# Two message-passing layers on a graph: more of layer 1's gate products made in layer 0, and a new deal of PSUM banks

## Chip, cores and metric

One core of one Trainium2 chip. The metric is device time in microseconds (us), from the first to the last instruction with what lies around them. TensorE multiplies, VectorE and ScalarE do elementwise work, GpSimd issues the gathers by index, SyncE issues the plain transfers. TensorE's products go to PSUM, which the kernel uses as eight banks of 512 float32 per partition.

## The reference, cut to what matters

2,500 nodes with 256 features, 80,000 edges sorted by destination, 64 attributes and one of 8 types per edge.

```python
# layer 0: relational convolution, W[r] = sum_b comp[r, b] * basis[b]
msg = H[src, etypes]                                   # H = x @ W[r]
x = _layernorm(x + segment_sum(msg, dst) + x @ loop_weight + bias_param)
# layer 1: gated messages
ei = concatenate([x[src], edge_attr], axis=-1)
core = maximum(ei @ W1 + b1, 0.0) @ W2 + b2
gate = sigmoid(ei @ Wg + bg)
out = segment_sum(gate * core, dst) + x
x = _layernorm(x + _layernorm(out) * gamma + beta)
```

`x @ W1[:256]` and `x @ Wg[:256]` are made once per node into a table, and the table's rows are gathered per edge. What stays to be made per edge in layer 1 is the product of the 64 attributes with `W1[256:]` and with `Wg[256:]` (the gate half), then the second product with `W2`. The gate's attribute product does not depend on layer 0, so it can be made at any time.

## The kernel before

**Tiling.** Edges come in 625 tiles of 128. Five tiles are a group (125 groups). In layer 1 two tiles are a step (313 steps), four groups or ten steps are a period (31 periods, and three steps over). `ten` is the number of a step in its period, 0 to 9.

**Layer 0.** Each group takes five gathers of x rows on GpSimd (L463), a ring of `RING0 = 5` groups deep: the gathers of group g wait until the sums of group g-5 were added (`x_used`). VectorE weighs a one-hot matrix (`whot`, L1076), TensorE multiplies it with the rows (L780), VectorE adds the result (`sumT`, L1087). In four of every five rounds of five groups a tile of 125 nodes is finished beside this (`mix_x`, `mix_sums`, `turn_x1`, `table`) and its row of the table written. Beside it runs the "spill": one unit per group of 256 edges, whose gate product is made ahead. A unit is a load of attributes (SyncE), a cast and a subtraction that split the numbers into a high and a low half (L1157, L1159), four products (L769, L770) into bank 3, a copy (L1154) and a store of 256 KB to DRAM (`z_dram`). The spill covers four steps of each period, `SPILLED = (2, 4, 7, 9)`, 31 x 4 = 124 units.

**Layer 1.** Every step k (a "tick") has this order on TensorE: transposes of the gathered rows of step k into the pre-activation bank (L905), the edge products of step k+1 (L887 for W1; L893 and L894 for the gate, left out for a spilled step), the second product of step k-1 (L919 to L921, twelve products). At tick 1 follow the sums of the last period (L859), at tick 3 their transposes (L869). ScalarE: `h_hi` (L644) after the transposes, the sigmoid (L653), then the bias as seed of banks 4 and 5 (L658). VectorE: the gate's sum (L1308, from PSUM or, for a spilled step, from `z_s`), the message of step k-2 (L1293), `h_lo` (L1315). At ticks 2, 4, 7 and 9 VectorE also splits a group's attributes (L1215, in two operations), at 0, 3, 5 and 8 makes one-hots (L1045), at 6 and 8 adds sums (L1284). From the thirteenth period on the output nodes are finished beside this: two changes of ScalarE's function table per period (L610, L653).

Banks of layer 1: 0 and 1 for the pre-activation, 2 and 3 for the gate, by turns. So the edge products of step u wait for `h_lo` of step u-2:

```python
if not (static(u) and u < 2):
    pe.wait_ge(lo_ready, u - 1)
    pe.wait_ge(pre_ready, u - 1)
```

## Time and profile before

| | |
|---|---|
| median of 3 runs | 1790.33 us (1788.42 to 1793.42) |
| the profiled execution's own time | 1794.09 us |
| its span, first to last instruction | 1792.3 us |
| TensorE busy | 1526.0 us, 85% |
| VectorE busy | 1317.5 us, 74% |
| GpSimd busy | 1233.5 us, 69% |
| ScalarE busy | 758.8 us, 42% |

A group of instructions is named by line, engine and operation. An operation's own duration is longer than its distance to the next one where the engine overlaps them, so distances of starts are read for throughput. "Idle before" is the engine's idle time just before the instruction, with what ended it.

### The profile page before, as it was taken

What the parts mean: (1) busy time and instruction counts of PE and PEld (TensorE: products, weight loads), DVE (VectorE), ACT (ScalarE), POOL (GpSimd) and SP (SyncE); (2) the same over time, 40 slices, a digit from 0 to 9 for tenths busy, and PEclk for the clock granted to TensorE, in tenths of its full rate; (3) what the DMA queues carried; (4) which work ended last, traced back from release to release, by engine and by line L of the source; (5) the groups of instructions that cost most, each with busy time, mean ns of one, the idle gap of its engine ahead of it and who ended that gap; (6) DMA issues with size and microseconds to landing.
All of it is one profiled execution on the core that took longest, in us unless ns stands there. A gap on an engine that the chain in (4) does not pass through costs nothing.

```text
span 1792.3 us, 39797 instructions
## 1 busy us (share of the span) xinstructions
PE 1526.0 (85%) x12004; PEld 1405.5 (78%) x12004; DVE 1317.5 (74%) x2875; ACT 758.8 (42%) x1307; POOL 1233.5 (69%) x1257
## 2 busy tenths in 40 slices
PE   4677677768758776777999999999999999999996
PEld 3666566667757766665999999999999999999995
DVE  7567566666666656654788878888888888888886
ACT  3000000000000000001666766667878787878785
POOL 7777777777777777772776666666666666666661
PEclk9788889888888889888999999999999999999998
DMA  6555555555555555554888888787888877777782
GB/s 187 150 167 168 162 167 171 164 161 169 171 155 172 167 158 162 164 161 141 253 263 243 246 249 242 244 248 236 243 244 242 243 242 237 235 237 239 238 241 57
DMA packets 191168, 360.08 MB, mean 201 GB/s; under 512 B 70209, under 2 KB 88590, under 8 KB 191090
## 3 DMA queue, kind: packets, MB, share of 16 engines
q0 software_dynamic: 80000, 245.84, 46.7%
q1 hardware_dynamic: 94664, 97.52, 17.5%
q10 hardware_dynamic: 16426, 15.82, 3.0%
q8 instruction: 32, 0.52, 0.1%
q14 instruction: 46, 0.38, 0.1%
HBM read 316.30 MB, written 42.75 MB: 200 GB/s over the span
## 4 chain that ended last, share of the span: by engine, by line
PE 35%; POOL 29%; issue 17%; DVE 10%; ACT 4%; DVEq 3%; DMA 2%; POOLq 0%; SPq 0%; ACTq 0%
POOL x_rows L463 28%; PE bank L919 5%; PE bank L921 5%; PE bank L920 5%; PE bank L887 5%; PE bank L905 5%; PE bank L859 3%; DVE msg L1293 2%; DVE h_lo L1315 2%; DVEq L1256 2%; PE bank L893 2%; PE bank L894 2%; DVE edge_r L1215 1%; ACT L653 1%; PE bank L780 1%
## 5 line engine op out<-in xcount | busy, mean ns | idle before, releaser
L478 POOL DMA_INDIRECT rows<-node_table,src_slot x625 | 609.4, 975 | 329.1 <-issue 160.1
L463 POOL DMA_INDIRECT x_rows<-in_x,src_slot x625 | 621.2, 994 | 193.3 <-issue 188.9
L780 PE MATMUL bank<-whot,x_rows 128*128 128x128 f32 x2500 | 384.4, 321 | 211.8 <-DMA x_rows<-in_x,src_slot 177.5
L780 PEld LDWEIGHTS bank<-whot,x_rows 128*128 128x128 f32 x2500 | 362.9, 232 | 230.1 <-issue 145.8
L919 PE MATMUL bank<-w_hi,h_hi 128*128 128x256 f32 x1250 | 348.9, 279 | 6.8 <-ACT bank L658 6.8
L921 PE MATMUL bank<-w_hi,h_lo 128*128 128x256 f32 x1250 | 347.2, 278 | 0.0
L920 PE MATMUL bank<-w_lo,h_hi 128*128 128x256 f32 x1250 | 346.8, 277 | 0.0
L644 ACT ACTIVATE h_hi<-bank 128x512 fp32r<-128x512 f32 x313 | 186.2, 595 | 158.8 <-PE bank L905 157.1
L919 PEld LDWEIGHTS bank<-w_hi,h_hi 128*128 128x128 f32 x1250 | 234.6, 188 | 10.0 <-issue 9.9
L1293 DVE TENSOR_TENSOR msg<-rows,bank 128x512 f32<-128x512 f32 x313 | 212.4, 679 | 39.7 <-PE bank L859 35.7
L1315 DVE SCALAR_TENSOR_TENSOR h_lo<-bank,h_hi 128x512 fp32r<-128x512 f32 x313 | 214.6, 686 | 36.6 <-ACT h_hi L644 34.1
L921 PEld LDWEIGHTS bank<-w_hi,h_lo 128*128 128x128 f32 x1250 | 234.7, 188 | 0.0
L920 PEld LDWEIGHTS bank<-w_lo,h_hi 128*128 128x128 f32 x1250 | 234.6, 188 | 0.0
L653 ACT ACTIVATE rows<-rows 128x512 f32<-128x512 f32 x313 | 196.4, 628 | 66.0 <-DVE rows L1308 65.7
L887 PE MATMUL bank<-edge_r,we_hi 128*128 128x256 f32 x626 | 191.1, 326 | 11.4 <-DVE h_lo L1315 6.9
L905 PE MATMUL bank<-ident,rows 128*128 128x128 f32 x1250 | 190.5, 274 | 6.0 <-DMA rows<-node_table,src_slot 6.0
L658 ACT ACTIVATE bank<-b_bc 128x512 f32<-128x512 f32 x313 | 186.7, 597 | 0.0
L1154 DVE COPY z_s<-bank 128x512 f32<-128x512 f32 x124 | 85.3, 688 | 106.1 <-PE bank L770 101.6
L887 PE MATMUL bank<-edge_r,we_lo 128*128 128x256 f32 x626 | 161.9, 282 | 0.0
L905 PEld LDWEIGHTS bank<-ident,rows 128*128 128x128 f32 x1250 | 142.3, 140 | 20.1 <-issue 12.8
L1087 DVE TENSOR_TENSOR sumT<-sumT,bank 128x256 f32 x125 | 52.7, 422 | 138.6 <-PE bank L780 112.3
L1308 DVE TENSOR_TENSOR rows<-bank,rows 128x512 f32<-128x512 f32 x189 | 129.9, 687 | 13.4 <-DMA rows<-node_table,src_slot 7.9
(107 smaller groups left out, 2253.6 us busy)
## 6 DMA issues: line engine op xcount, KB each, us to landing
edge_gates<-z_s SPq DMA_DIRECT2D x124, 256.0 KB, 2.6
z_s<-edge_gates SPq DMA_DIRECT2D x124, 256.0 KB
edge_f<-in_edge_T SPq DMA_DIRECT2D x125, 160.0 KB
x_rows<-in_x,src_slot POOLq DMA_INDIRECT x625
rows<-node_table,src_slot POOLq DMA_INDIRECT x625, 4.3
e_f<-in_edge_spilled_T SPq DMA_DIRECT2D x124, 64.0 KB
node_table<-table_s ACTq DMA_DIRECT2D x20, 250.0 KB
src_slot<-in_src SPq DMA_DIRECT2D x250, 2.5 KB, 4.0
```

Source lines behind the costliest of these rows:

```text
L463: pool.indirect_dma_start(out=x_rows[:, q * GROUP + j, :], out_offset=None, in_=x, in_offset=bass.IndirectOffsetOnAxis(ap=src_slot[:, q, j ...
L478: pool.indirect_dma_start(out=rows[:, at, :], out_offset=None, in_=h_table, in_offset=bass.IndirectOffsetOnAxis(ap=src_slot[:, four, j:j + ...
L653: act.activation(gates, gates, ACT.Sigmoid).then_inc(gate_ready, 1)
L658: act.activation(by_edge(4, u, ten), b2_bc[:, :].rearrange("p (o d) -> p o d", o=1).to_broadcast([P, width_of(u), D]), ACT.Copy).then_inc( ...
L780: last = pe.matmul(bank[5 + slot][:, c * NB * WIN:(c + 1) * NB * WIN], x_rows[:, q * GROUP + j, c * P:(c + 1) * P], whot[:, slot, j, :, :] ...
L887: last = pe.matmul(bank[ten % 2][:, c * 2 * P:(c * 2 + width) * P], part[:, c * P:(c + 1) * P], edges, start=(c == 0 and part is we_hi), s ...
L905: last = pe.matmul(bank[ten % 2][:, to:to + P], rows[:, at + j, c * P:(c + 1) * P], ident[:, :], is_transpose=True, start=False, stop=(j = ...
L919: pe.matmul(to, hi, w2_hi[:, c, :], start=False, stop=False, skip_group_check=True)
L920: pe.matmul(to, hi, w2_lo[:, c, :], start=False, stop=False, skip_group_check=True)
L921: last = pe.matmul(to, lo, w2_hi[:, c, :], start=False, stop=(c == C - 1), skip_group_check=True)
L1293: dve.tensor_tensor(msg[:, msg_slots(u, ten), :], rows[:, row_slots(u, ten)[1], D:2 * D], by_edge(4, u, ten), ALU.mult).then_inc(msg_ready, 1)
L1315: dve.scalar_tensor_tensor(out=h_lo[:, half, :, 0:wide], in0=pre_turned(u, ten), scalar=0.0, in1=h_hi[:, half, :, 0:wide].bitcast(F32), op ...
```

## The change

`SPILLED` becomes five steps of ten, every odd one, in all periods but the last: 30 x 5 = 150 units. `SPILL_UNITS` says at which group of a round of five they are made: two each at the first three, none at the last two. Their buffers `e0_f`, `e0_r`, `z0_s` become double, and the second unit's products go to bank 4. In layer 1 the gate (now only of even steps) has bank 3 alone, and the pre-activation goes through banks 0, 1 and 2 by the table `PRE_BANKS`; `last_use` finds for each step who used its bank last and waits for that one. `split_lo` splits a group in one operation. `hot1` moves in SBUF. The weights are split one group earlier.

```diff
-SPILLED = (2, 4, 7, 9)
+SPILLED = (1, 3, 5, 7, 9)
+SPILL_UNITS = ((0, 1), (2, 3), (4, 5), (), ())
+PRE_BANKS = (0, 1, 2, 0, 1, 2, 0, 1, 2, 1)
...
+        def spills_at(q, i, lag):
+            i, q = i + (q - lag) // RING0, (q - lag) % RING0
+            if static(i) and not 0 <= i < G // RING0:
+                return []
+            return [(PER_ROUND * i + r, r % 2, PER_ROUND // 2 * i + r // 2) for r in SPILL_UNITS[q]]
+
+        def banks_of(u, ten):
+            if static(u) and u >= PER * SPILLED_QUADS:
+                return ten % 2, 3 - ten % 2
+            return PRE_BANKS[ten], None if ten in SPILLED else 3
+
+        def last_use(u, ten, which):
+            b = banks_of(u, ten)[which]
+            for back in range(1, PER):
+                if static(u) and u < back:
+                    return None
+                if b in banks_of(u - back, (ten - back) % PER):
+                    return back, banks_of(u - back, (ten - back) % PER)[0] == b
...
             def spilled_gates(s, half):
...
-                    lhs = e0_r[:, j * P:(j + 1) * P]
-                    to = bank[3][:, j * D:(j + 1) * D]
+                    lhs = e0_r[:, half, j * P:(j + 1) * P]
+                    to = bank[3 + half][:, j * D:(j + 1) * D]
...
-                        pe.wait_ge(edge_split, 2 * (at[0] + 1))
-                    if not (static(u) and u < 2):
-                        pe.wait_ge(lo_ready, u - 1)
-                        pe.wait_ge(pre_ready, u - 1)
+                        pe.wait_ge(edge_split, at[0] + 1)
+                    mine = banks_of(u, ten)
+                    for which in range(1 if spilled(u, ten) else 2):
+                        if last := last_use(u, ten, which):
+                            pe.wait_ge(lo_ready if last[1] else pre_ready, u - last[0] + 1)
...
+                for s, half, turn in spills_at(q, i, 2):
                     dve.wait_ge(z0_ready, s + 1)
-                    if not (static(s) and s == 0):
-                        dve.wait_ge(z0_out, 16 * s)
-                    dve.tensor_copy(z0_s[:, :], bank[3][:, :]).then_inc(z0_kept, 1)
-                if (s := spill_at(g, 1)) is not None:
-                    dve.wait_ge(e0_in, 16 * (s + 1))
-                    dve.tensor_copy(e0_r[0:DE, :], e0_f[:, :]).then_inc(e0_hi, 1)
+                    if not (static(s) and s < 2):
+                        dve.wait_ge(z0_out[half], 16 * turn)
+                    dve.tensor_copy(z0_s[:, half, :], bank[3 + half][:, :]).then_inc(z0_kept, 1)
+                for s, half, turn in spills_at(q, i, 1):
+                    dve.wait_ge(e0_in[half], 16 * (turn + 1))
+                    if not (static(s) and s < 2):
+                        dve.wait_ge(z0_ready, s - 1)
+                    dve.tensor_copy(e0_r[0:DE, half, :], e0_f[:, half, :]).then_inc(e0_hi, 1)
...
-            def split_lo(g, q, half):
+            def split_lo(g, q):
...
-                dve.tensor_tensor(edge_r[DE:P, q, at], edge_f[:, q, at], edge_r[0:DE, q, at].bitcast(F32),
+                dve.tensor_tensor(edge_r[DE:P, q, :], edge_f[:, q, :], edge_r[0:DE, q, :].bitcast(F32),
                                   ALU.subtract).then_inc(edge_split, 1)
```

How it moves instructions, at three places. On TensorE in layer 1, the edge products of the odd step 3, at tick 2; before:

```order
L905 MATMUL bank0<-ident,rows 128x128
L887 MATMUL bank1<-edge_r,we_hi 128x256 [waits pre_ready,lo_ready]
L887 MATMUL bank1<-edge_r,we_lo 128x256
L887 MATMUL bank1<-edge_r,we_hi 128x256
L887 MATMUL bank1<-edge_r,we_lo 128x256
L893 MATMUL bank3<-we_hi,edge_r 128x256
L894 MATMUL bank3<-we_lo,edge_r 128x256
L893 MATMUL bank3<-we_hi,edge_r 128x256
L894 MATMUL bank3<-we_lo,edge_r 128x256
L919 MATMUL bank5<-w2_hi,h_hi 128x256 [waits core_seeded,lo_ready]
```

and of the change, the odd step 1 at tick 0:

```order
L936 MATMUL bank0<-ident,rows 128x128
L912 REGISTER_ALU
L918 MATMUL bank1<-edge_r,we_hi 128x256 [waits lo_ready]
L918 MATMUL bank1<-edge_r,we_lo 128x256
L918 MATMUL bank1<-edge_r,we_hi 128x256
L918 MATMUL bank1<-edge_r,we_lo 128x256
L950 MATMUL bank5<-w2_hi,h_hi 128x256 [waits core_seeded,lo_ready]
```

An odd step has no gate products left on TensorE and no wait for the gate's bank; even steps have theirs, in bank 3. On VectorE in layer 0, between the sum of one group and the type one-hot of the next; before, the same at every group:

```order
L1087 TENSOR_TENSOR sumT0<-sumT0,bank6 128x8x32
L1154 COPY z0_s<-bank3 128x512 [waits z0_out,z0_ready]
L1157 CAST e0_r<-e0_f 64x256 [waits e0_in]
L1159 TENSOR_TENSOR e0_r<-e0_f,e0_r 64x256 [waits e0_hi]
L1054 TENSOR_TENSOR type_hot<-typ_f,iota 128x40
```

and of the change, at the third group of a round:

```order
L1118 TENSOR_TENSOR sumT0<-sumT0,bank5 128x8x32
L1184 COPY z0_s<-bank3 128x512 [waits z0_out0,z0_ready]
L1184 COPY z0_s<-bank4 128x512 [waits z0_out1,z0_ready]
L1189 CAST e0_r<-e0_f 64x256 [waits z0_ready,e0_in0]
L1191 TENSOR_TENSOR e0_r<-e0_f,e0_r 64x256 [waits e0_hi]
L1189 CAST e0_r<-e0_f 64x256 [waits z0_ready,e0_in1]
L1191 TENSOR_TENSOR e0_r<-e0_f,e0_r 64x256 [waits e0_hi]
L1085 TENSOR_TENSOR type_hot<-typ_f,iota 128x40
```

Counting from the first group of a round as 0, the two copies stand at groups 2, 3 and 4, the two splits at 1, 2 and 3, and at group 0 there is nothing. On VectorE in layer 1, the split of a group's attributes after `h_lo`; before and after:

```order
L1315 SCALAR_TENSOR_TENSOR h_lo<-bank0,h_hi 128x512 [waits hi_ready]
L1213 ISA
L1215 TENSOR_TENSOR edge_r<-edge_f,edge_r 64x320 [waits edge_hi] x2
L1306 REGISTER_ALU [waits row_in7,row_in6]
L1308 TENSOR_TENSOR rows<-bank3,rows 128x2x256 [waits z_ready]
```

```order
L1344 SCALAR_TENSOR_TENSOR h_lo<-bank1,h_hi 128x512 [waits hi_ready]
L1246 TENSOR_TENSOR edge_r<-edge_f,edge_r 64x640 [waits edge_hi]
```

It stands at the same place, in one operation of 640 elements per partition.

## Rows read from the trace of the kernel before

**Rows 1.** The page, part 2: slices of the span, and part 4: the chain

```profile
POOL 7777777777777777772776666666666666666661
...
PE 35%; POOL 29%; issue 17%; DVE 10%; ACT 4%; DVEq 3%; DMA 2%; POOLq 0%; SPq 0%; ACTq 0%
```

**Rows 2.** Stretches: layer 0, layer 1 without and with finishing nodes

```profile
core 0: us, PE busy (x) PEld busy (x) DVE busy (x) ACT busy (x) POOL busy (x), PEclk, DMA share, GB/s
10.00:818.00 808.00, 592.94 (x3571) 532.14 (x3572) 505.00 (x1240) 45.67 (x79) 618.48 (x623) 0.87 0.56 165
862.00:1250.00 388.00, 383.62 (x3544) 363.35 (x3543) 321.66 (x615) 265.38 (x473) 266.64 (x274) 1.00 0.82 249
1250.00:1750.00 500.00, 490.40 (x4501) 461.36 (x4500) 439.30 (x908) 402.48 (x689) 326.33 (x335) 1.00 0.80 240
```

**Rows 3.** GpSimd's gathers of layer 0, 50 to 780 us, and its waits

```profile
L463 POOL DMA_INDIRECT x_rows<-in_x,src_slot x564: 942/946/1586, 49.9 to 779.6; - x188
...
POOL x_rows L463 <- issue: 170.6, 560, 0.3
POOL x_rows L463 <- DVEq L1092: 1.2, 4, 0.3
```

**Rows 4.** Groups by line, 50 to 780 us (busy, mean ns, idle before)

```profile
L1154 DVE COPY z_s<-bank 128x512 f32<-128x512 f32 x112 | 77.1, 688 | 96.5 <-PE bank L770 92.0 <-DMA edge_gates<-z_s 4.3
...
L1159 DVE TENSOR_TENSOR e_r<-e_f,e_r 64x256 fp32r<-64x256 f32 x112 | 47.1, 421 | 3.9
...
L1157 DVE CAST e_r<-e_f 64x256 fp32r<-64x256 f32 x112 | 34.0, 304 | 7.5 <-DMA e_f<-in_edge_spilled_T 7.2
```

**Rows 5.** One copy per period, its first and last start, two stretches

```profile
L636 ACT ACTIVATE sum_rows<-bank x13: 377/378/379, 888.0 to 1236.4; 128x256 f32<-128x256 f32 x13
...
L636 ACT ACTIVATE sum_rows<-bank x16: 377/377/378, 1295.9 to 1743.0; 128x256 f32<-128x256 f32 x16
```

**Rows 6.** Timeline of TensorE: start, us, operation

```profile
1606.50 0.60 PE L905 MATMUL bank<-ident,rows 128*128 128x128 f32 x4
1606.85 0.37 PE L887 MATMUL bank<-edge_r,we_hi 128*128 128x256 f32 x1
...
1607.42 0.28 PE L893 MATMUL bank<-we_hi,edge_r 128*128 128x256 f32 x1
...
1607.89 0.28 PE L919 MATMUL bank<-w_hi,h_hi 128*128 128x256 f32 x1
...
1609.30 0.60 PE L905 MATMUL bank<-ident,rows 128*128 128x128 f32 x4
...
1611.74 0.60 PE L905 MATMUL bank<-ident,rows 128*128 128x128 f32 x4
1612.60 0.38 PE L887 MATMUL bank<-edge_r,we_hi 128*128 128x256 f32 x1 [0.27 <-DVE h_lo L1315]
```

**Rows 7.** Timeline of VectorE in the same stretch

```profile
1605.49 0.69 DVE L1315 SCALAR_TENSOR_TENSOR h_lo<-bank,h_hi 128x512 fp32r<-128x512 f32 x1 [0.24 <-ACT h_hi L644]
...
1609.01 0.68 DVE L1315 SCALAR_TENSOR_TENSOR h_lo<-bank,h_hi 128x512 fp32r<-128x512 f32 x1
1609.72 0.91 DVE L1215 TENSOR_TENSOR edge_r<-edge_f,edge_r 64x320 fp32r<-64x320 f32 x2
...
1611.87 0.68 DVE L1315 SCALAR_TENSOR_TENSOR h_lo<-bank,h_hi 128x512 fp32r<-128x512 f32 x1
...
1614.39 0.68 DVE L1315 SCALAR_TENSOR_TENSOR h_lo<-bank,h_hi 128x512 fp32r<-128x512 f32 x1
```

**Rows 8.** Timeline of all engines, ten steps' seam with finishing nodes

```profile
1589.84 0.68 DVE L1315 SCALAR_TENSOR_TENSOR h_lo<-bank,h_hi 128x512 fp32r<-128x512 f32 x1
...
1591.96 1.28 ACT L610 ACT_TABLE_LOAD   x1 [0.75 <-DVE f_mv L1223]
...
1593.53 0.60 ACT L644 ACTIVATE h_hi<-bank 128x512 fp32r<-128x512 f32 x1
...
1596.98 0.36 PE L919 MATMUL bank<-w_hi,h_hi 128*128 128x256 f32 x1 [0.29 <-ACT bank L658]
```

More of the change, by code:

```diff
@@ L44, in build @@
     KB = C * NB
-    SPILLS = len(SPILLED) * QUADS
-    assert SPILLS == G - 1
+    PER_ROUND = sum(len(unit) for unit in SPILL_UNITS)
+    SPILLS = PER_ROUND * (G // RING0)
+    SPILLED_QUADS = SPILLS // len(SPILLED)
+    assert SPILLED_QUADS * len(SPILLED) == SPILLS and SPILLED_QUADS == QUADS - 1 and PER_ROUND % 2 == 0
     assert G % QUAD == 1 and NT * NODE_TILE == N and 2 * DE == P and KB == 8
@@ L320, in spilled @@
         def spilled(u, ten):
-            return ten in SPILLED and not (static(u) and u >= PER * QUADS)
-        def spill_at(g, lag):
-            return None if static(g) and not 0 <= g - lag < SPILLS else g - lag
+            return ten in SPILLED and not (static(u) and u >= PER * SPILLED_QUADS)
+        def spills_at(q, i, lag):
[14 more added lines that the diff above has]
+                    return back, banks_of(u - back, (ten - back) % PER)[0] == b
         def width_of(u):
@@ L346, in pre_turned @@
         def pre_turned(u, ten):
-            return bank[ten % 2][:, :].rearrange("p (c e) -> p c e", c=C)[:, :, 0:width_of(u) * P]
+            return bank[banks_of(u, ten)[0]][:, :].rearrange("p (c e) -> p c e", c=C)[:, :, 0:width_of(u) * P]
         def by_edge(first, u, ten):
-            return bank[first + ten % 2][:, 0:width_of(u) * D].rearrange("p (j d) -> p j d", d=D)
+            return bank[first][:, 0:width_of(u) * D].rearrange("p (j d) -> p j d", d=D)
         def settle(eng):
@@ L375, in load_src0, with load_spilled @@
                 sp.dma_start(src_slot[:, q, :], src[g, :, :]).then_inc(src0_in[q], 16)
-            def load_spilled(s):
-                if static(s) and s == 0:
+            def load_spilled(s, half):
+                if static(s) and s < 2:
                     sp.wait_ge(floats_ready, 2)
@@ L392, in load0 @@
                     load_src0(q, g, i)
-                if (s := spill_at(g, RING0 + 2)) is not None:
-                    store_gates(s)
-                if (s := spill_at(g, RING0)) is not None:
-                    load_spilled(s)
+                for s, half, _ in spills_at(q, i, RING0 + 2):
+                    store_gates(s, half)
+                for s, half, _ in spills_at(q, i, RING0):
+                    load_spilled(s, half)
             for g in range(2 * RING0):
@@ L402, in _ @@
                     load0(q, RING0 * i + q, i)
-            for g in range(G, SPILLS + RING0 + 2):
+            for g in range(G, G + RING0 + 2):
                 load0(g % RING0, g, g // RING0)
@@ L432, in _ @@
                 if four == 0:
-                    sp.wait_ge(z0_out, 16 * SPILLS)
+                    for half in range(2):
+                        sp.wait_ge(z0_out[half], 16 * (SPILLS // 2))
                     sp.wait_ge(xb_out, 16 * NT)
                 load_gates(four, 0)
+            load_gates(QUAD, 0)
             with sp.Fori(1, NT + 1) as it:
@@ L444, in _ @@
                     load_gates(four, it)
+                load_gates(QUAD, it)
+            for four in range(QUAD):
+                load_edges(four, QUADS - 1)
             load_edges(0, QUADS)
@@ L757, in table, with spilled_gates @@
                 last.then_inc(table_mm, 1)
-            def spilled_gates(s):
+            def spilled_gates(s, half):
                 if static(s) and s == 0:
@@ L802, in time @@
                 def time(u, i):
-                    if (s := spill_at(PERIOD * i + u, 2)) is not None:
-                        spilled_gates(s)
+                    for s, half, _ in spills_at(u % RING0, PERIOD // RING0 * i + u // RING0, 2):
+                        spilled_gates(s, half)
                     if at := group0_at(u, i):
@@ L819, in alone @@
                 def alone(q, g, i):
-                    if (s := spill_at(g, 2)) is not None:
-                        spilled_gates(s)
+                    for s, half, _ in spills_at(q, i, 2):
+                        spilled_gates(s, half)
                     group(q, g, i)
@@ L886, in edge_products @@
                         for part in (we_hi, we_lo):
-                            last = pe.matmul(bank[ten % 2][:, c * 2 * P:(c * 2 + width) * P],
+                            last = pe.matmul(bank[mine[0]][:, c * 2 * P:(c * 2 + width) * P],
                                              part[:, c * P:(c + 1) * P], edges,
@@ L891, in edge_products @@
                         lhs = pair[:, (at + j) * P:(at + j + 1) * P]
-                        to = bank[2 + ten % 2][:, j * D:(j + 1) * D]
+                        to = bank[mine[1]][:, j * D:(j + 1) * D]
                         pe.matmul(to, lhs, we_hi[:, D:2 * D], start=True, stop=False)
@@ L904, in turn_rows @@
                             to = (c * 2 + j) * P
-                            last = pe.matmul(bank[ten % 2][:, to:to + P], rows[:, at + j, c * P:(c + 1) * P],
+                            last = pe.matmul(bank[banks_of(u, ten)[0]][:, to:to + P], rows[:, at + j, c * P:(c + 1) * P],
                                              ident[:, :], is_transpose=True, start=False,
@@ L1130, in group @@
                         settle(dve)
-                        spill(g)
+                        spill(q, i)
                     def whole(n):
@@ L1140, in layer0 @@
                     rounds(dve, RING0, group)
-                    spill(G)
                     dve.wait_ge(sum0_added, G * windows)
```

58 lines of the change are left out of this document (27 added, 31 removed).

## Prediction

> **What bounds the kernel now.** I read the page's slices first and look for the seam: GpSimd at seven tenths for the first half and six for the second [rows 1]. The chain that ended last gives TensorE 35% and GpSimd 29% of the span [rows 1]: two stages with two bounds. The stretches say which. In 10 to 818 us TensorE is busy 592.9 of 808 us and VectorE 505.0, in 862 to 1250 us TensorE is busy 383.6 of 388 [rows 2]. From 1250 us on, where the output nodes are finished too, it is 490.4 of 500, and VectorE 439.3 [rows 2].
>
> In layer 0 the bound is GpSimd's issue. 564 gathers begin between 49.9 and 779.6 us, one each 1.296 us (729.7 / 563), a median of 0.946 us plus 170.6 / 560 = 0.30 us of issue; in all of it GpSimd waited for VectorE 1.2 us and for nothing else [rows 3]. Five gathers are 6.48 us per group. TensorE and VectorE follow, with time to spare.
>
> In layer 1 the bound is a loop of TensorE, VectorE and ScalarE, and a busy share of 99% hides its waits. The copy of the sums comes once per period: (1236.4 - 888.0) / 12 = 29.03 us, and with the finishing of nodes (1743.0 - 1295.9) / 15 = 29.81 us [rows 5]. Inside a period the starts of TensorE show what a step costs [rows 6]. The gate products go from 1607.42 to 1607.89, 0.47 us for four of them; their durations of 0.28 us each overlap and would give more than double. The step from 1606.50 takes 2.80 us with them, so 2.33 without. And one wait stands out: transposes at 1611.74, next products only at 1612.60, where 1606.50 to 1606.85 shows 0.35 to be enough. These 0.51 us ended with VectorE's `h_lo`, started at 1611.87 [rows 7]: the edge products of step 0 need the bank of step 8. VectorE is behind there: its `h_lo` start at 1605.49, 1609.01, 1611.87 and 1614.39, that is 3.52, 2.86 and 2.52 us apart, on average more than TensorE's steps of 2.33 and 2.80.
>
> In periods that finish nodes there is a second wait. `h_lo` of step 1 at 1589.84 leads to a table load at 1591.96, this to `h_hi` at 1593.53, and, over the second table load, to the seed for which the second product waits until 1596.98 [rows 8]. From there TensorE goes to step 6, whose `h_lo` at 1605.49 waited for ScalarE [rows 7], and VectorE goes without a wait from there to step 1 of the next period. This loop, 29.8 us long, sets the period.
>
> **Layer 1, the gate products.** One more step of ten loses its four: 0.47 us per period of TensorE. Without finishing they are on the path, since TensorE is the bound but for the waits. With finishing, of the steps between the seed's wait and step 6's `h_lo`, step 5 is newly spilled and step 4 no longer; step 4's products run while TensorE would wait for the seed, step 5's were on the loop: again 0.47.
>
> **The waits.** With three banks the products of step u+1 need `h_lo` three steps back, except where the table reuses a bank after two: step 9 after 7, step 1 after 9. (Step 0 now follows 6.) So the wait of 0.51 us at tick 9 goes; the second product there needs `h_lo` of step 8 only after 0.35 + 0.57 us more. What is late next: at tick 8, `h_lo` of step 7 starts 2.51 us after step 7's transposes (1609.01 - 1606.50), is usable some 0.75 later, at 3.26, and TensorE wants it at 2.80 + 0.35 = 3.15, a wait of 0.1. At tick 0, `h_lo` of step 9 comes at 2.51 + 2.86 + 2.52 - 0.09 = 7.80, usable at 8.55; TensorE wants it at 2.80 + 2.33 + 0.1 + 2.80 + 0.35 = 8.38, a wait of 0.2. Together 0.3 us against 0.51: 0.2 us gained. Bounds: nothing gained if VectorE's lateness comes back in full as these two waits, 0.5 if they vanish.
>
> **The split in one operation.** The pair lasts 0.91 us [rows 7]. The trace has no 64x640 subtraction; 512 elements take 0.688 and 256 take 0.421 [rows 4], so 640 by the same slope about 0.82. This saves 0.09 us four times per period on VectorE, and two of them (steps 7 and 9) lie on the loop with the table loads: 0.2. Where no nodes are finished, it is in the 0.2 of the waits already.
>
> So both kinds of period lose 0.47 + 0.2 = 0.67 us. Bounds: 0.2 (TensorE's products go and VectorE or ScalarE keeps the pace, gaining by its splits only) to 1.2. Thirty periods: 30 x 0.67 = 20.1 us. The last full period makes all its gates itself: 4 x 0.47 = 1.9 us more on TensorE, less the two waits that they cover, 0.51 us and about as much behind the seed: 0.9 back. Layer 1: **-19.2 us** (-5 to -36).
>
> SyncE reloads one unit more per period. They wait for gate sums that VectorE has done at that tick, before the split that SyncE waited for anyway; GpSimd is busy 326.3 of 500 us there [rows 2], so its supply keeps.
>
> **Layer 0.** 26 units more (150 for 124). On VectorE each is 0.688 + 0.304 + 0.421 = 1.41 us [rows 4], 37 us in all; on TensorE four products. I cost them at nothing on the path, for GpSimd covers them: only a release of x rows more than four groups late, 4 x 6.48 = 26 us, would reach it. Per round VectorE has 6 x 1.41 = 8.5 instead of 7.1 us, of 32.4 us, and it waited 92.0 us for the spill's products alone [rows 4]. Two units in three groups and none in the first also keeps the spill away from the slot behind the node products. What they can do is slow the gathers: the mean gather, 1.296 - 0.305 = 0.991 us, is 0.045 above its median of 0.946 [rows 3], 25 us over 564. If all of that came from the 112 units there, a unit would cost 0.23 us and 26 of them 5.9; by share of VectorE's work (1.41 of 505.0 / 125 = 4.04 us per group, 35%) 2.1. I take **+2**, between 0 and 6.
>
> Ordered by the Trainium skill ("SBUF — State Buffer", SBUF: two separate sides), a VectorE copy from SBUF to SBUF in its two-port mode locks GpSimd out for the whole instruction, and descriptors of its gathers can't be written meanwhile. It speaks against this change, since each unit brings such a copy. By this rule and the cast's 0.304 us the 26 units would cost 7.9 us in place of 2, and the time would be 1779. The trace agrees only in part: 112 casts so blocked would explain 34 us, more than the 25 us that all excess amounts to.
>
> **Seam of the layers.** The last spill is one group earlier and its products leave TensorE's queue there, four of 0.28 us and a copy of 0.69 less, while the groups before it are heavier by a unit, 1.4 us. I take 0, with 1.5 to either side.
>
> **Sum.** -19.2 + 2 = -17.2 us. On the profiled execution 1794.1 - 17.2 = 1776.9; that execution stands 3.8 us (0.2%) above the median, so against the median 1790.3 - 17.2 = **1773 us**.
>
> **Rivals.**
> *VectorE and ScalarE keep the pace* (chance 0.17). TensorE's time saved comes back as waits for `h_lo` or the seed. For it: VectorE's pace of 3.52 and 2.86 at steps 6 to 8, and the loop through two table loads. Against: half of the periods have no table loads. 30 x 0.2 to 0.35 minus 2 gives 1782 to 1786.
> *The waits vanish* (0.12). VectorE's free time after the sums of tick 1 suffices to the end of a period: 30 x 1.0 to 1.2 minus 2 gives 1756 to 1762.
> *The spill sets layer 0's pace* (0.10), slower. Three heavy groups in a row leave VectorE, whose queue holds the copies in order before the next `whot`, later at each round; at an accumulated 26 us the gathers stop for `x_used`. Then each unit's 1.41 us is on the path, +37 us: 1790 - 19 + 37 = 1808. It decides once a round of VectorE and its waits is over 32.4 us. Against: GpSimd's 1.2 us of waiting.
> *It doesn't do what it says, or the parts cancel* (0.08): the gate halves leave TensorE, but the gathers pay 6 us or more and layer 1 gains by the low bound: 1785 to 1795.
> The forecast has 0.53, with 1764 to 1781 as its own range.
>
> **Numbers.** A change under 0.3% (5.4 us) can't be told from none here. Faster by more: the forecast, vanished waits and most of the first rival, 0.81; within 0.3%: 0.10; slower: 0.09. The range 1759 to 1788 leaves out the slower cases and the ends.
>
> **What would show it.** In the changed profile the copy of the sums should come each 28.4 us without finishing and 29.1 with it, waits of edge products should stand at steps 9 and 1, the wait behind the seed should stay, and gathers of layer 0 should be 1.296 to 1.305 us apart with no wait for VectorE. It is wrong if the periods keep 29.5 us or more, or the gathers of layer 0 lie more than 1.31 us apart.

## The result, and the profile after

Timed in turn on one chip, the changed kernel takes 1778.23 us (median of 7 executions, 1772.20 to 1783.69), the kernel before 1790.39 us (7, 1787.32 to 1793.42). The ratio is 0.9923 (95% interval 0.9908 to 0.9938): by it 13.8 us faster, between 11.1 and 16.5 (the two medians as they stand differ by 12.2). The forecast was 17.2 us and 1773 us, with 1759 to 1788 as its range. The profiled execution took 1774.13 us, with a span of 1772.3 us, 20.0 less than before's. Part of these 20.0 us is the choice of executions: the changed kernel's profiled one lies 4.1 us under its median, before's (1794.09) 3.7 above.

The stretches of the changed kernel (to be read beside [rows 2]):

```profile
10.00:818.00 808.00, 585.47 (x3667) 524.66 (x3668) 536.74 (x1317) 45.71 (x79) 619.09 (x621) 0.89 0.59 175
862.00:1250.00 388.00, 386.68 (x3580) 367.02 (x3579) 327.74 (x580) 278.88 (x487) 274.95 (x279) 1.00 0.85 263
1250.00:1750.00 500.00, 494.81 (x4554) 466.58 (x4556) 444.14 (x860) 408.95 (x702) 330.00 (x335) 1.00 0.80 245
```

VectorE has 31.7 us more to do in layer 0 (536.74 for 505.00) and GpSimd is as busy as it was. In layer 1 all engines are a little busier, for nearly the same work comes faster. The copy of the sums, once per period, in the two stretches (beside [rows 5]):

```profile
L667 ACT ACTIVATE sum_rows<-bank x13: 381/382/383, 888.7 to 1228.5; 128x256 f32<-128x256 f32 x13
...
L667 ACT ACTIVATE sum_rows<-bank x16: 373/379/383, 1286.6 to 1723.1; 128x256 f32<-128x256 f32 x16
```

(1228.5 - 888.7) / 12 = 28.32 us without finishing, 0.71 less than before; (1723.1 - 1286.6) / 15 = 29.10 with it, 0.71 less. Forecast were 28.4 and 29.1. TensorE's timeline over ticks 7 to 0 of one period (beside [rows 6]; L936 are the transposes that open a tick, L918 the first edge product):

```profile
1589.42 0.60 PE L936 MATMUL bank<-ident,rows 128*128 128x128 f32 x4
1589.77 0.37 PE L918 MATMUL bank<-edge_r,we_hi 128*128 128x256 f32 x1
...
1592.22 0.60 PE L936 MATMUL bank<-ident,rows 128*128 128x128 f32 x4
...
1592.66 0.38 PE L918 MATMUL bank<-edge_r,we_hi 128*128 128x256 f32 x1
...
1594.59 0.60 PE L936 MATMUL bank<-ident,rows 128*128 128x128 f32 x4
...
1594.94 0.37 PE L918 MATMUL bank<-edge_r,we_hi 128*128 128x256 f32 x1
...
1597.39 0.60 PE L936 MATMUL bank<-ident,rows 128*128 128x128 f32 x4
1597.95 0.38 PE L918 MATMUL bank<-edge_r,we_hi 128*128 128x256 f32 x1
```

From transposes to the first edge product are 0.35 us where nothing waits (1589.42, 1594.59), 0.44 at tick 8 and 0.56 at tick 0. The wait of 0.51 us at tick 9 is gone and 0.2 us at tick 0 have come in its place, as forecast. The 0.1 us at tick 8 are not new, as the forecast took them to be. The kernel before, whose transposes of that tick start at 1609.30 [rows 6], has them too:

```profile
1609.75 0.38 PE L887 MATMUL bank<-edge_r,we_hi 128*128 128x256 f32 x1
```

The same holds over all periods. The medians from transposes to edge products are 0.42 to 0.44 us at tick 8 in both kernels; at tick 9 they are 0.85 before and 0.35 changed, at tick 0 0.35 before and 0.56 changed. The waits so fell by 0.3 us per period. TensorE's lists of waits, 900 to 1700 us, before and then changed, show that the wait behind the seed of the second product stays:

```profile
PE bank L887 <- DVE h_lo L1315: 6.4, 24, 0.3
PE bank L919 <- ACT bank L658: 4.7, 16, 0.3
```

```profile
PE bank L950 <- ACT bank L689: 5.5, 17, 0.4
```

The split of a group's low halves is one operation, at 0.82 us as estimated (VectorE's timeline, beside [rows 7]):

```profile
1597.21 0.68 DVE L1344 SCALAR_TENSOR_TENSOR h_lo<-bank,h_hi 128x512 fp32r<-128x512 f32 x1
1597.93 0.82 DVE L1246 TENSOR_TENSOR edge_r<-edge_f,edge_r 64x640 fp32r<-64x640 f32 x1
```

Layer 0: the gathers of 50 to 780 us and what GpSimd waited for (beside [rows 3]), then VectorE's operations there (beside [rows 4]):

```profile
L494 POOL DMA_INDIRECT x_rows<-in_x,src_slot x562: 942/946/1597, 50.0 to 779.6; - x188
...
POOL x_rows L494 <- issue: 170.0, 558, 0.3
POOL x_rows L494 <- DVEq L1123: 1.2, 4, 0.3
```

```profile
L1107 DVE TENSOR_TENSOR whot<-hot,comp_e 128x640 f32<-128x640 f32 x111 | 91.7, 826 | 4.5 <-DVE hot L1076 0.2
L1184 DVE COPY z_s<-bank 128x512 f32<-128x512 f32 x134 | 86.3, 683 | 25.7 <-PE bank L801 20.8 <-DMA edge_gates<-z_s 4.4
L1191 DVE TENSOR_TENSOR e_r<-e_f,e_r 64x256 fp32r<-64x256 f32 x136 | 57.3, 421 | 4.7
```

The gathers come 729.6 / 561 = 1.301 us apart, 0.004 more than before, and still nothing on VectorE holds GpSimd's queue. VectorE waits 20.8 us for the spilled products where it waited 92.0: time in which it stood idle took up the added work. What layer 0 loses all the same comes another way, shown below.

### The profile page after: what moved, and what is told of

It reads as the page before. It is cut to its first block, busy times and chain, and to the rows that moved or that the text cites. A ratio compares the mean times of both kernels' runs of the same rounds, so it can differ in the third digit from the quotient of the medians.

```text
span 1772.3 us, 40026 instructions
## 1 busy us (share of the span) xinstructions
PE 1502.3 (85%) x12004; PEld 1384.6 (78%) x12004; DVE 1340.1 (76%) x2828; ACT 763.7 (43%) x1307; POOL 1243.9 (70%) x1257
## 4 chain that ended last, share of the span: by engine, by line
PE 38%; POOL 30%; issue 16%; DVE 8%; DMA 4%; ACT 3%; DVEq 1%; POOLq 0%; SPq 0%; ACTq 0%
POOL x_rows L494 29%; PE bank L950 6%; PE bank L952 6%; PE bank L918 6%; PE bank L951 6%; PE bank L936 5%; DMA x_rows<-in_x,src_slot 2%; PE bank L889 2%; PE bank L811 2%; DVE msg L1322 2%; PE bank L925 1%; PE bank L924 1%; DVE edge_r L1246 1%; DVE h_lo L1344 1%; ACT L684 1%
## 5 line engine op out<-in xcount | busy, mean ns | idle before, releaser
L509 POOL DMA_INDIRECT rows<-node_table,src_slot x625 | 616.1, 986 | 299.3 <-issue 174.8
L811 PE MATMUL bank<-whot,x_rows 128*128 128x128 f32 x2500 | 370.6, 314 | 224.2 <-DMA x_rows<-in_x,src_slot 193.0
L811 PEld LDWEIGHTS bank<-whot,x_rows 128*128 128x128 f32 x2500 | 351.9, 226 | 253.3 <-issue 173.8
L936 PE MATMUL bank<-ident,rows 128*128 128x128 f32 x1250 | 190.6, 275 | 9.5 <-DMA rows<-node_table,src_slot 9.5
L918 PE MATMUL bank<-edge_r,we_hi 128*128 128x256 f32 x626 | 191.1, 326 | 1.7 <-DVE edge_r L1246 1.7
L918 PE MATMUL bank<-edge_r,we_lo 128*128 128x256 f32 x626 | 161.8, 281 | 0.0
L936 PEld LDWEIGHTS bank<-ident,rows 128*128 128x128 f32 x1250 | 142.3, 140 | 23.5 <-issue 12.8
L566 ACT ACTIVATE std<-mv,eps 125x1 f32<-125x1 f32 x20 | 5.9, 295 | 296.1 <-DVE mv L1212 296.1
L918 PEld LDWEIGHTS bank<-edge_r,we_hi 128*128 128x128 f32 x626 | 119.3, 191 | 9.8 <-DVE h_lo L1344 5.1
```

The costliest lines, as they stand in the source:

```text
L509: pool.indirect_dma_start(out=rows[:, at, :], out_offset=None, in_=h_table, in_offset=bass.IndirectOffsetOnAxis(ap=src_slot[:, four, j:j + ...
L811: last = pe.matmul(bank[5 + slot][:, c * NB * WIN:(c + 1) * NB * WIN], x_rows[:, q * GROUP + j, c * P:(c + 1) * P], whot[:, slot, j, :, :] ...
L918: last = pe.matmul(bank[mine[0]][:, c * 2 * P:(c * 2 + width) * P], part[:, c * P:(c + 1) * P], edges, start=(c == 0 and part is we_hi), s ...
L936: last = pe.matmul(bank[banks_of(u, ten)[0]][:, to:to + P], rows[:, at + j, c * P:(c + 1) * P], ident[:, :], is_transpose=True, start=Fals ...
```

## Where the time went, by stage

Three points cut the span: the start of the last x gather, the start of the first gather of the table's rows (between them lies the seam of the layers), and the first copy of the sums. Layer 0 has the same program in five profiled kernels with the new steps (the changed one, `e1`, `e2`, `e4` and `e10`), and before's in three with the old steps (before, once more before, and `e8`). Means over these:

| | old steps (3) | new steps (5) | forecast |
|---|---|---|---|
| last x gather starts | 818.2 (817.1 to 819.5) | 821.9 (820.1 to 824.1) | +2 |
| from there to the first row gather | 29.9 (28.6 to 31.3) | 28.1 (27.2 to 29.4) | 0 |
| first copy of the sums | 889.8 (888.0 to 891.5) | 891.4 (888.7 to 893.0) | +2 |

Layer 0 lost 3.7 us and the seam gave 1.8 back by the means, though the seam's two ranges overlap. From the first copy to the end are 904.3 us before (1792.3 - 888.0) and 883.6 changed (1772.3 - 888.7): -20.7, against a forecast of -19.2. The pieces: twelve distances of 0.71 each are 8.5, fifteen with finishing are 10.5, the two between the stretches 1.4, the rest 0.3. One of the twelve stands out: the changed kernel's first distance is 29.28 us, its other eleven 28.15 to 28.40 with a mean of 28.23, which is 0.80 less than before. In seven other kernels with the same steps and banks the twelve have means of 28.25 to 28.30 (`e10`: 28.36). At the end 1.2 us are given back: the last two distances are 29.45 and 29.61 us, where before had 29.81 and 29.47.

## The experiments

Twelve kernels in three batches, each with the kernel before on the same chip. "Periods" are without and with finishing. The kernel before took 1793.96, 1792.05 and 1795.16 us in the three batches, so ratios compare and times do so only roughly. All but `e8` and `before_again` are the changed kernel with an edit.

| | time, us | ratio to before | last x gather | periods |
|---|---|---|---|---|
| before | 1790.39 | 1 | 817.1 | 29.03, 29.81 |
| changed | 1778.23 | 0.9923 (0.9908 to 0.9938) | 820.1 | 28.32, 29.10 |
| e1_split_halves | 1781.40 | 0.9928 (0.9911 to 0.9945) | 823.4 | 28.32, 29.22 |
| e2_two_banks | 1786.45 | 0.9959 (0.9947 to 0.9971) | 824.1 | 28.71, 29.31 |
| e3_units_spread | 1778.08 | 0.9902 (0.9887 to 0.9918) | 822.0 | 28.30, 29.09 |
| e4_no_table_loads | 1764.74 | 0.9841 (0.9826 to 0.9856) | 820.8 | 28.25, 28.55 |
| e6_subtract_twice | 1776.23 | 0.9905 (0.9882 to 0.9928) | 817.9 | 28.25, 29.10 |
| e8_three_banks_old_steps | 1855.59 | 1.0342 (1.0317 to 1.0367) | 819.5 | 31.00, 31.79 |
| e10_variances_and_reload_early | 1792.14 | 0.9991 (0.9977 to 1.0004) | 821.3 | 28.36, 29.77 |
| e11_whot_in_two | 1765.32 | 0.9841 (0.9820 to 0.9863) | 811.1 | 28.25, 29.09 |
| e12_whot_in_four | 1764.47 | 0.9824 (0.9811 to 0.9838) | 807.1 | 28.27, 29.10 |
| e15_two_and_root_table_early | 1763.03 | 0.9824 (0.9802 to 0.9845) | 809.4 | 28.27, 29.07 |
| e17_units_not_split | 1766.50 | 0.9844 (0.9829 to 0.9858) | 805.9 | 28.30, 29.20 |

### The parts of layer 1's gain

**The split in two operations again** (`e1_split_halves`).

```diff
-dve.tensor_tensor(edge_r[DE:P, q, :], ...
+for half in range(2):
+    dve.tensor_tensor(edge_r[DE:P, q, at], ...
```

> The change with one part undone: a group's low halves are split in two operations of 320 again. By my theory (the loop over VectorE and two table loads sets the periods that finish nodes) VectorE is 0.09 us later per split, two of them on the loop: these 17 periods go from 29.1 to 29.3 us, the others stay at 28.2 to 28.3, in all +3 to +4 us. Rival (the split lies beside other work everywhere): both kinds of period unchanged, 0 us.

Measured: 28.32 and 29.22 us. With finishing it is 0.12 more, about 2 us of the whole (15 x 0.12). Without finishing the two means agree only by the changed kernel's first distance of 29.28 us. The medians of the twelve are 28.33 here and 28.20 to 28.29 in the nine other kernels that have the three banks, the new steps and the split in one operation, so some 0.1 us goes there too: the loop with the table loads isn't the only place where the split counts. In time the two kernels can't be told apart (0.9928 and 0.9923).

**Two banks instead of three** (`e2_two_banks`). With every other step spilled only one gate bank is used, so this is also the new steps with before's banks.

```diff
-PRE_BANKS = (0, 1, 2, 0, 1, 2, 0, 1, 2, 1)
+PRE_BANKS = (0, 1, 0, 1, 0, 1, 0, 1, 0, 1)
```

> The change with the third pre-activation bank taken away (banks 0 and 1 by turns, the gate still alone in bank 3). By my theory the edge products of step 0 wait again for h_lo of step 8, 0.45 us at tick 9, and the 0.2 us before step 1's products go: +0.25 us per period, 28.4 to 28.5 without finishing, some +5 to +8 us in all. Rival (alternate spilled steps alone gave the waits back, the third bank is worth nothing): unchanged within 2 us.

Measured: 28.71 and 29.31 us, ratio 0.9959. Waits for `h_lo` are back (900 to 1240 us):

```profile
PE bank L918 <- DVE h_lo L1344: 1.9, 10, 0.2
```

The list has only idle time of the engine. The starts show two waits in a period without finishing: from transposes to edge products are 0.78 us at tick 9 and 0.56 at tick 1 (medians), where 0.35 are enough. By the periods the third bank is worth 0.39 and 0.21 us; the fewer gate products with the split 0.32 and 0.50.

**The banks with the old steps** (`e8_three_banks_old_steps`: before, with the new deal of banks and `SPILLED = (2, 4, 7, 9)`).

> The kernel before with the banks part alone: three banks for the pre-activation and one for the gate, but the old set of spilled steps (none of the 26 added units of layer 0, and the gate products of those steps stay on TensorE in layer 1). By the prediction's terms: the 26 steps fewer were 0.47 us of the period (1.7 of 2 gate products in it), so this kernel should hold a period of about 28.6 to 28.8 us without finishing if the waits are what the banks take away, and up to 29.1 if the third bank is worth nothing without the fewer steps. Theory 'the banks are the larger part': most of the 0.7 us per period comes with them (28.5). Theory 'the products are the larger part': 28.9 or more. In layer 0 no unit is added, so the last row gather starts at 817 to 818 us as in the kernel before; if it starts at 820 or later, layer 0's loss in the changed kernel was not the units'. Time 1776 to 1788 us.

Measured: 31.0 and 31.8 us, 3.4% slower than before. No expectation came near. TensorE's waits from 900 to 1240 us, and the longest kind in its timeline and VectorE's:

```profile
PE bank L904 <- DVE rows L1325: 21.7, 21, 1.9
```

```profile
1128.51 0.60 PE L922 MATMUL bank<-ident,rows 128*128 128x128 f32 x4
...
1130.86 0.39 PE L904 MATMUL bank<-edge_r,we_hi 128*128 128x256 f32 x1 [1.75 <-DVE rows L1325]
```

```profile
1129.19 0.89 DVE L1232 TENSOR_TENSOR edge_r<-edge_f,edge_r 64x320 fp32r<-64x320 f32 x2
1130.11 0.69 DVE L1325 TENSOR_TENSOR rows<-bank,rows 128x512 f32<-128x512 f32 x1
```

Old steps 0 and 1, and 5 and 6, both make their gate on TensorE. With one gate bank the second of a pair waits until VectorE has added the first one's gate, which here stands behind the split of the low halves: two waits per period, 21.7 us in 21. So the change's parts aren't additive: the new deal of banks costs 2.0 us of a period net with the old steps. With every other step TensorE waits for no gate sum (`e2` and the changed kernel have no such row), and only the single gate bank frees the third one for the pre-activation.

### The loop through the table loads

**No root and no table loads** (`e4_no_table_loads`; the standard deviations are left out).

```diff
-act.activation(f_std[0:T, halves, :], f_mv[0:T, halves, 1:2], ACT.Sqrt,
+act.activation(f_std[0:T, halves, :], f_mv[0:T, halves, 1:2], ACT.Identity,
```

> The change with the square root of the output nodes' deviation in layer 1 left out (the value is passed on as it is), so that ScalarE never changes its function table there; the output is not the reference's. By my theory the loop through the two table loads sets the finishing periods: they fall from 29.1 to 28.2 to 28.5 us, the wait behind the seed at tick 3 goes, -10 to -15 us. Rival (VectorE's pace sets them): they stay at 29.0 or above, less than 3 us gained.

Measured: 28.25 and 28.55 us, ratio 0.9841. Without the loads a finishing period costs 0.3 us over a plain one in place of 0.8: the loop that the prediction read from [rows 8] sets these periods in the changed kernel.

**Both loads out of the way** (`e10_variances_and_reload_early`).

```diff
+act.activation(warm[0:T, :], eps[0:T, 0:1], ACT.Sigmoid)     # behind the root
...
-if (m := beat_at(k, beat, PER + 1)) is not None:
+if (m := beat_at(k, beat, PER)) is not None:
     variance_of_sums(m)
```

> The changed kernel with the finishing loop's two table loads moved out of the wait: both variance steps at the first tick of their beat in place of the second, and a small sigmoid right behind the root, so that the table comes back before the seed of the gate asks for it. Theory 'the loop through the two table loads sets the finishing periods' (run without the root and its loads: 28.55 in place of 29.1 us per finishing period): finishing periods of 28.4 to 28.7 us, the others as they are (28.3), time 1764 to 1772 us. Theory 'the root's own latency is the loop, wherever it stands': 29.1 stays, 1778 us. Rival on the other side: ScalarE's queue stands at the root or the new wait before it, what is queued behind (keep copy, high halves) comes late and the finishing periods grow to 29.3 us or more.

Measured: 29.77 us with finishing, 0.7 worse, and the whole gain of the change is gone. The rival named there came true (ScalarE, 1500 to 1531 us):

```profile
1524.45 0.63 ACT L689 ACTIVATE rows<-rows 128x512 f32<-128x512 f32 x1 [1.89 <-DVE rows L1342]
...
1526.33 1.28 ACT L643 ACT_TABLE_LOAD   x1
1527.62 0.29 ACT L643 ACTIVATE f_std<-f_mv,eps 125x2 f32<-125x2 f32 x1
1527.93 1.28 ACT L647 ACT_TABLE_LOAD   x1
1529.23 0.20 ACT L647 ACTIVATE warm<-eps 125x1 f32<-125x1 f32 x1
1529.34 0.58 ACT L680 ACTIVATE h_hi<-bank 128x512 fp32r<-128x512 f32 x1
```

Both loads now stand ahead of `h_hi`, on which VectorE's `h_lo` and the second product depend, and the gate sum for which ScalarE waits 1.89 us is queued on VectorE behind the moved variance operations.

**The root's load alone early** (`e15_two_and_root_table_early`, on top of the two operations below).

```diff
+act.activation(warm[0:T, :], eps[0:T, 0:1], ACT.Sqrt)     # ahead of the wait
 if halves.start == 0:
     act.wait_ge(fvar_ready[0], beat + 1)
```

> The changed kernel with the product of the one-hot factors in two operations, and in layer 1 a small square root of a constant ahead of ScalarE's wait for the variance, so that its table is loaded while the variance is still being made (0.75 us of that wait stand ahead of the 1.28 us load now). The table load comes up to 0.75 us earlier in each finishing period; the second load stays. Theory 'the loop through the two loads is what finishing costs' (0.55 us of a period went when the root and both loads were left out): finishing periods of 28.5 to 28.7 us in place of 29.1, time 1755 to 1760 us. Theory 'the second load alone sets it', since it stands behind the high halves and ahead of the gate: finishing periods stay at 29.0 to 29.1 and the time at 1764 to 1766 us. Layer 0 as with two operations: last row gather at 811 us.

Measured: 29.07 us with finishing, nothing gained. The load starts 0.57 us earlier relative to the sums, but `h_hi` then waits for TensorE, and the second load follows where it did:

```profile
1478.22 1.28 ACT L641 ACT_TABLE_LOAD   x1
1479.51 0.20 ACT L641 ACTIVATE warm<-eps 125x1 f32<-125x1 f32 x1
...
1480.34 0.60 ACT L680 ACTIVATE h_hi<-bank 128x512 fp32r<-128x512 f32 x1 [0.44 <-PE bank L941]
...
1481.23 1.28 ACT L689 ACT_TABLE_LOAD   x1
```

Taking the root's load out of the wait gains nothing. That leaves, for the 0.55 us that `e4` gained, the second load, between the high halves and the gate; this is by elimination, for no run moved the second load alone.

### Layer 0

**Units one per group** (`e3_units_spread`).

```diff
-SPILL_UNITS = ((0, 1), (2, 3), (4, 5), (), ())
+SPILL_UNITS = ((0,), (1,), (2,), (3,), (4, 5))
```

> The change with its 150 units laid over all five groups of a round (1, 1, 1, 1, 2) instead of two each in the first three. If GpSimd's issue alone sets layer 0, the x gathers stay 1.300 us apart and the time is the same within 2 us. Rival one: three heavy groups crowd VectorE and slow the gathers, then they come 0.005 us closer and the time falls 3 us or more. Rival two: the empty group behind the node products was worth something, then PE or VectorE is late and it is slower by 2 us or more.

Measured: last x gather at 822.0, seam 29.0 us, ratio 0.9902. Where the units stand made no difference to the gathers.

**Each subtraction twice** (`e6_subtract_twice`: 150 more operations of 0.42 us between the cast and the subtraction).

> The changed kernel, with each spill unit's subtraction of layer 0 (0.42 us on VectorE, two operands out of SBUF) done a second time into a scratch tile, 150 times in all. It reads what one such operation costs the chain of row gathers, which sets layer 0's pace. Theory 'held to the end of the operation': a gather whose point some 0.13 us after its start falls inside the operation ends 0.82 us after the operation's end, and one operation of length D costs D*D / (2 * 1.30 us) on average: 0.07 us if the two subtractions act apart, 0.07 + 0.20 us if they act as one of 0.84 us. So the last row gather starts 10 us later than in the changed kernel (822 us there), 30 us if back to back. Theory 'share of the excess', by which the prediction priced a unit (the excess over the floor spread over all VectorE work): +6 us. Theory 'the gathers' time is not VectorE's doing, the 3 to 5 us that layer 0 lost came from run to run': no change, 820 to 824 us. The Trainium skill, 'SBUF - State Buffer', section 'SBUF: two separate sides', names copies of one input for the lock; if only those held the gathers, this addition would do nothing. Layer 1 as in the changed kernel, 28.3 and 29.1 us per period.

Measured: last x gather at 817.9 us. Neither +6 nor +10; the other way round if anything. What the gathers wait for, below, resolves it.

**The split left out** (`e17_units_not_split`).

```diff
+if not (static(s) and s < 2):
+    dve.sem_inc(e0_hi, 1)
+    dve.sem_inc(e0_split, 1)
+    continue
 dve.tensor_copy(e0_r[0:DE, half, :], e0_f[:, half, :]).then_inc(e0_hi, 1)
```

> The changed kernel with VectorE's two split operations (cast 0.30 us, subtraction 0.42 us) left out of 148 of the 150 spill units of layer 0; TensorE's products, the copies and the transfers stay, the factors of the spilled products are then those of the first two units, so the output is wrong. Doing the subtraction twice moved the start of the last row gather not at all (817.9 us against 820.1), which this turns round. Theory 'VectorE's unit work costs the gathers what its overlap with them says': 0.10 us for each unit, the last gather starts 15 us earlier, at 803 to 808 us. Theory 'what the prediction priced' (0.08 us for each unit): 808 to 811 us. Theory 'the split of a unit costs the gathers nothing, only the long product of the one-hot factors does' (two halves of it gave 9 to 11 us): 817 to 821 us.

Measured: 805.9 us, 16.0 earlier than the mean of 821.9, 0.11 us for each of 148 units. Left out, the split gives what its theory said; with its subtraction doubled, it costs nothing.

**The product of the one-hot factors in two operations, and in four** (`e11_whot_in_two`, `e12_whot_in_four`).

```diff
+for part in [slice(0, 2), slice(2, 4)]:
     dve.tensor_tensor(
-        whot[:, slot, :, :, :],
+        whot[:, slot, :, part, :],
```

> The changed kernel with layer 0's product of the two one-hot factors (0.83 us on VectorE, two operands out of SBUF, 128 times) made in two operations of half the bases each. Theory 'held to the end of the operation': a gather is held for what is left of the operation in which its point falls, so 0.827 us costs 0.26 us on average and two of 0.45 us cost 2 * 0.08 us: 0.10 to 0.13 us less in each of some 125 groups, and the last row gather starts 9 to 16 us earlier (806 to 813 us), if the lock is let go between the two. Theory 'one stretch of work, however it is cut': the lock goes on over the two, which together are 0.07 us longer: the last gather starts at 822 to 828 us. Theory 'share of the excess': the same VectorE work and a little more, 822 to 824 us. Layer 1 unchanged.

> The changed kernel with layer 0's product of the one-hot factors made in four operations of one basis each (about 0.27 us, 128 groups) in place of one of 0.83 us; two operations brought the last row gather from 820 to 811 us and the time to 1765 us. Theory 'a gather is held for what is left of the operation in which its point falls': four of 0.27 us cost 0.11 us for each group against 0.16 us with two and 0.26 us with one, so another 3 to 6 us: last gather at 805 to 808 us, time 1760 to 1763 us. Theory 'one pass of work between the two, whatever its length': no more than two operations gave, 811 to 813 us. On the other side: VectorE's fixed cost of four operations (0.06 us each) makes it late for the other work of a group, 815 us or more. Layer 1 unchanged.

Measured: 811.1 and 807.1 us, ratios 0.9841 and 0.9824. VectorE works longer (2 x 0.488 and 4 x 0.321 us a group, in place of 0.826), and the gathers go faster:

```profile
L494 POOL DMA_INDIRECT x_rows<-in_x,src_slot x568: 942/946/1270, 49.3 to 779.0; - x190
```

That is of the kernel with two operations: the longest gather is 1270 ns in place of 1597. With four it is 1182. Four gain nothing over two in time; seam and layer 1 of that execution took the 4 us back.

**Before, profiled once more** (`before_again`).

> The kernel before once more, for a second profile of its layer 0. The loss of layer 0 in the changed kernel is read from the start of the last row gather: 817.1 us before, 817.9 to 824.1 us in seven profiles with the new steps (mean 821.6). If the added units cost what the mean says, this profile shows 816 to 819 us; if the spread is one of executions alone, 820 to 824 us. Periods of 29.0 and 29.8 us, span 1787 to 1793 us.

Measured: last x gather at 818.0, span 1793.6 us, periods 29.0 and 29.8. So most of the 4 us are the added units' and not one execution's.

### What holds a gather

GpSimd and VectorE from 443 to 451 us of the changed kernel:

```profile
443.93 0.99 POOL L494 DMA_INDIRECT x_rows<-in_x,src_slot  x1 [0.30 <-issue]
445.23 1.12 POOL L494 DMA_INDIRECT x_rows<-in_x,src_slot  x1 [0.31 <-issue]
446.65 0.94 POOL L494 DMA_INDIRECT x_rows<-in_x,src_slot  x1 [0.30 <-issue]
...
449.15 1.34 POOL L494 DMA_INDIRECT x_rows<-in_x,src_slot  x1 [0.30 <-issue]
```

```profile
443.82 0.28 DVE L1189 CAST e_r<-e_f 64x256 fp32r<-64x256 f32 x1 [0.28 <-issue]
...
445.11 0.42 DVE L1191 TENSOR_TENSOR e_r<-e_f,e_r 64x256 fp32r<-64x256 f32 x1
446.86 0.69 DVE L1234 TENSOR_TENSOR table_s<-bank,bx_bc 125x512 f32<-125x512 f32 x1 [1.33 <-PE bank L787]
...
448.85 0.82 DVE L1107 TENSOR_TENSOR whot<-hot,comp_e 128x640 f32<-128x640 f32 x1
```

The three long gathers end at 444.92, 446.35 and 450.49 us, each 0.82 us after the end of one VectorE operation (444.10, 445.53, 449.67). An undisturbed one lasts 0.946 us, so a gather is held if the operation still runs 0.13 us (0.946 - 0.82) after the gather's start; the last section adds which operations, and that they have to be the first to start. I took each of the 625 gathers of a trace and looked for a VectorE operation that ended 0.81 to 0.83 us before it did; what the gather has over 0.946 us is then that operation's. Sums in us:

| | held in all | one-hot product | split of the units | last x gather |
|---|---|---|---|---|
| before | 30.1 | 18.7 | 5.4 | 817.1 |
| before, again | 31.8 | 17.7 | 6.1 | 818.0 |
| changed | 34.0 | 18.8 | 7.6 | 820.1 |
| subtraction twice | 31.7 | 13.9 | 11.6 | 817.9 |
| product in two | 24.5 | 9.5 | 8.5 | 811.1 |
| product in four | 21.2 | 5.9 | 7.9 | 807.1 |
| no split | 19.8 | 15.5 | 0.1 | 805.9 |

The split of the units is their cast and subtraction together. The start of the last gather less the sum held is 785.9 to 787.0 us in all seven rows: the held time is all but the whole difference between these layers 0, and under 2 us of it find no operation. The rows explain the two results that contradicted each other. A second subtraction does add 4.0 us of its own, but VectorE's operations then stand otherwise to the gathers, and the one-hot product holds 4.9 us less. Without the split the product holds 3.3 us less on top of the split's own 7.5, and the remaining 3.4 of the 14.2 come from the other operations.

## Why the prediction was right, point by point

**Layer 1, per period: right, with one term too small.** Forecast -0.67 in both kinds, measured -0.71 in both, and -0.80 without finishing if the first distance is left out. The parts as the prediction priced them: gate products -0.47, waits and split -0.2. The waits were mis-sized. The prediction set 0.1 us at tick 8 and 0.2 at tick 0 against the 0.51 at tick 9, but the 0.1 were already there before (1609.30 to 1609.75), so 0.3 us went and not 0.2, and 0.47 + 0.3 = 0.77. Measured apart: products with split -0.32 and -0.50, third bank -0.39 and -0.21. Without finishing, TensorE's starts account for both: the two banks of `e2` have 0.43 + 0.21 us of waits where before had 0.50, which leaves 0.47 - 0.14 = 0.33 of the products' gain, and the third bank then takes 0.43 away. With finishing both parts came as priced.

**The split in one operation: half right.** Forecast 0.2 us of a finishing period, measured 0.12; without finishing it was counted within the waits, and is some 0.1 by the medians.

**The end of the layer:** forecast 0.9 us back, measured 1.2.

**Layer 0: the other mis-sized term.** "I take **+2**, between 0 and 6": measured +3.7 at the last gather. The price of a unit by its share of VectorE's work (0.08 us) rests on a wrong cause. What its split holds directly is 0.05 us (7.6 / 150; before 5.4 / 124 = 0.04), so the 26 units' own part is about 1.8 us (7.6 less 5.8, the mean of the two profiles before); the rest is how the operations stand to the gathers, which is known only once the kernel has run. The copy out of PSUM, half of the unit's time, costs nothing.

**The Trainium skill's rule.** "SBUF — State Buffer", section "SBUF: two separate sides", was weighed for the cast only: 7.9 us if each cast locked GpSimd out for its whole length. Casts hold 0.7 to 1.1 us in all, before and after. The same section has a second clause that I passed over: an operation with two inputs in SBUF locks out a GpSimd operation that reads SBUF. That one the trace bears out: the one-hot product and the subtractions make 23.4 (18.7 + 4.7) of the 30.1 us held before.

**The seam.** Forecast 0 within 1.5; by the means it gave 1.8 back, just outside, with ranges that overlap.

**The sum.** By profiles 20.0 us between the two executions, and -20.7 + 1.6 = -19.1 with the means of the table; forecast -17.2. By time 13.8 in the first comparison, 17.6 and 17.0 in those of `e3` and `e6`, whose layer 1 is the same. The measured 1778.23 us is 5 us above the forecast's 1773 and inside its range, but the forecast gain of 17.2 lies just above the interval of 11.1 to 16.5. By stages, layer 1 was put 1.5 us too low, and layer 0 with the seam came near the +2 put down for it only because the seam gave back 1.8 us that nobody had forecast: that is luck. Why the changed kernel's seven executions spread over 11.5 us, before's over 6.1, no profile here shows; with it, the 5 us between the first comparison (13.8) and the stages (19.1) stay open.

**The rivals.** VectorE and ScalarE do keep the pace of finishing periods, but at the forecast's 29.1. The waits didn't vanish. VectorE still waits 20.8 us for the spill's products, so the spill doesn't set layer 0's pace, and even with each unit's subtraction doubled the gathers were no later.

## What to carry to other kernels

One part of a change can be worth less than nothing alone and a good deal beside the other (the deal of banks, `e8` and `e2`): before a bank is taken from one use, look for two neighbours in time that both need it. Of two table loads in a loop, taking one out of a wait may gain nothing (`e15`) and taking both ahead of other work may lose 0.7 us (`e10`); look first at what is queued behind each. And where GpSimd's issue is the bound, cut VectorE's long operations with two inputs in SBUF, even if VectorE then works longer: the one-hot product in two operations gave 9 to 11 us of layer 0, and with the change 1765.32 us (ratio 0.9841, 0.9820 to 0.9863), better than both kernels.

## What the chip showed that I had not expected

A gather issued by GpSimd is held only by some of VectorE's operations, and only by one that began before it and still runs 0.13 us after its start. Before, that point fell inside the one-hot product 82 times, inside the unit's subtraction 54 times and inside its cast 29 times. In 116 of these 165 cases the operation had begun at least 0.04 us before the gather, and all 116 gathers were lengthened (the product's 68 by 0.28 us on average, the subtraction's 33 by 0.14, the cast's 15 by 0.05). In the other 49 the gather had started first or at nearly the same time, and none was lengthened. There it is VectorE that gives way, by little: the four products that began between 0.03 us ahead of a gather's start and 0.02 us behind it last 0.84 to 0.89 us in place of 0.825. Inside operations that read PSUM the point fell 112 times, inside the reduction of one input 37 times and outside every operation 216 times, and one gather of all these was over 0.01 us longer.

So an operation can hold gathers only in its length less some 0.17 us, and for at most that long. This is why the cast of 0.30 us held so little (0.7 us in all, before), and why cutting the product in two brought 18.8 us to 9.5.
